# A convolution kernel on TensorE: one of eight row chunks moves its depthwise taps to ScalarE and VectorE

**Profile.** The page is one execution under the profiler, slowest core; times in us unless marked ns, Lnnn a source line. Parts: engine busy times, 40 slices in busy tenths (PEclk is TensorE's granted clock), DMA queues, the critical chain, the costliest instruction groups (busy, mean ns, idle before and its releaser), DMA issues.

```text
span 4083.4 us, 126041 instructions
## 1 busy us (share of the span) xinstructions
PE 4008.7 (98%) x49346; PEld 3123.1 (76%) x49346; DVE 2584.3 (63%) x4571; ACT 2289.5 (56%) x3561; POOL 1402.3 (34%) x1104
## 2 busy tenths in 40 slices
PE   7999999999999999999999999999999999999996
PEld 7999999999999997666666666666666666666662
DVE  7566666666666666566666666666666666665666
ACT  4777777777777774354454454454454454454453
POOL 3111111111111113344444444454454454454442
PEclk9999999999999999999999999999999999999998
DMA  2354444444444445744544544544544544544532
GB/s 66 87 140 131 131 131 131 131 131 132 131 132 131 132 131 141 161 106 100 146 107 96 146 109 95 146 109 95 146 109 99 142 110 100 139 113 100 137 97 62
DMA packets 366623, 487.59 MB, mean 119 GB/s; under 512 B 30304, under 2 KB 292704, under 8 KB 341856
## 3 DMA queue, kind: packets, MB, share of 16 engines
q1 hardware_dynamic: 363504, 484.86, 47.3%
q10 hardware_dynamic: 2928, 0.24, 0.0%
HBM read 350.78 MB, written 134.22 MB: 119 GB/s over the span
## 4 chain that ended last, share of the span: by engine, by line
PE 96%; DVE 3%; ACT 1%; issue 1%; POOL 0%; DMA 0%; DVEq 0%; SPq 0%; ACTq 0%; POOLq 0%
PE bank L890 27%; PE bank L700 19%; PE bank L873 14%; PE bank L692 13%; PE bank L927 6%; PE bank L685 6%; PE bank L909 5%; PE bank L918 5%; PE bank L879 1%; DVE gate L1514 1%; ACT t_gate L1124 0%; DVE gate L1207 0%; ACT rawc L1010 0%; DVE res L1498 0%; DVE stats L1504 0%
## 5 line engine op out<-in xcount | busy, mean ns | idle before, releaser
L890 PE MATMUL bank<-split,w_hi 128*128 128x512 f32 x4608 | 1210.6, 408 | 0.0
L651 POOL TENSOR_TENSOR split<-rawc,split 64x640 fp32r<-64x640 f32 (+1 forms) x512 | 778.7, 1521 | 788.5 <-DVE split L1406 758.4
L890 PEld LDWEIGHTS bank<-split,w_hi 128*128 128x128 f32 x4608 | 835.0, 190 | 189.8 <-issue 19.6
L1273 DVE TENSOR_TENSOR gate<-gate,bank 128x512 f32<-128x512 f32 x1024 | 635.0, 682 | 498.1 <-ACT gate L1033 497.8
L1097 ACT ACTIVATE t_gate<-bank,col_o 64x512 f32<-64x512 f32 x512 | 350.2, 684 | 1022.1 <-PE bank L890 1018.2
L1485 DVE SCALAR_TENSOR_TENSOR gate<-bank,col_o,t_gate 64x512 f32<-64x512 f32 x512 | 380.4, 743 | 810.9 <-ACT t_gate L1097 694.4
L700 PE MATMUL bank<-t_out,gate 128*64 128x67 f32 x24576 | 798.6, 223 | 2.2 <-ACT gate L1042 2.2
L700 PEld LDWEIGHTS bank<-t_out,gate 128*64 128x64 f32 x24576 | 762.5, 136 | 35.4 <-issue 1.5
L692 PE MATMUL bank<-t_out,res 64*128 64x134 f32 x8192 | 774.5, 278 | 2.2 <-DVE gate L1273 2.2
L692 PEld LDWEIGHTS bank<-t_out,res 64*128 64x128 f32 x8192 | 723.9, 187 | 20.2 <-issue 2.3
L606 POOL TENSOR_TENSOR res<-res,rawc 128x512 f32<-128x512 f32 x256 | 266.6, 1041 | 1256.9 <-PE bank L685 1248.5
(11 more groups left out here) (149 smaller groups left out, 2996.7 us busy)
## 6 DMA issues: line engine op xcount, KB each, us to landing
rawc<-l_out SPq DMA_DIRECT2D x192, 576.0 KB, 7.3
res<-in_x SPq DMA_DIRECT2D x256, 256.0 KB, 3.1
l_out<-res SPq DMA_DIRECT2D x256, 256.0 KB, 2.3
stage<-l_out SPq DMA_DIRECT2D x512, 128.0 KB, 3.0
res<-l_out SPq DMA_DIRECT2D x128, 512.0 KB, 6.9
out_y<-t_out SPq DMA_DIRECT2D x256, 256.0 KB, 3.3
rawc<-l_out SPq DMA_DIRECT2D x64, 544.0 KB, 6.4
stage<-in_L_conv_pw_w ACTq DMA_DIRECT2D x4, 32.0 KB, 4.0
```

The lines of the kernel that those rows point to most:

```text
L651: pool.tensor_tensor(low, rawc[lanes, slot, half * HALF_ROWS + lo:half * HALF_ROWS + hi, :], low, ALU.subtract).then_inc(split_done, 1)
L890: mm = nc.tensor.matmul(acc[:, :], w_hi[:, t, :], window(slice(0, P), i % 2, t), start=False, stop=(t == 8), skip_group_check=True)
L1273: nc.vector.tensor_tensor(zc, zc, Z_BANKS[2 * i + c][:, :], ALU.max).then_inc(z_ready, 1)
```

**Timings so far.**

- median of 3 runs: 4083.55 us (4080.85 to 4083.57)
- the profiled execution, its own time: 4085.22 us
- its span: 4083.4 us
- PE busy (TensorE, matmuls): 4008.7 us, 98%
- DVE busy (VectorE): 2584.3 us, 63%
- ACT busy (ScalarE): 2289.5 us, 56%
- POOL busy (GpSimd): 1402.3 us, 34%
- chain that ended last: PE 96%, DVE 3%, ACT 1%
- granted TensorE clock, 1850 to 3990 us: 1.00

**Computes.**

```python
def layer1(x):                          # x: (16, 64, 128, 128) float32
    y = ln2d(x, ln1_w, ln1_b)           # mean and variance over the image, per channel
    y = pw(y, pw1_w, pw1_b)             # pointwise, 64 -> 128 channels
    y = dwconv3(y, dw_w, dw_b)          # 3x3 depthwise, 128 channels, zero padding
    y = y1 * y2                         # simple gate: the two halves of the channels
    s = y.mean(axis=(2, 3), keepdims=True)
    y = y * sigmoid(pw(s, sca_w, sca_b))
    y = pw(y, pw2_w, pw2_b)             # 64 -> 64
    x = x + beta1 * y
    y2 = ln2d(x, ln2_w, ln2_b)
    y2 = pw(y2, pw3_w, pw3_b)           # 64 -> 128
    y2 = simple_gate(y2)
    y2 = pw(y2, pw4_w, pw4_b)           # 64 -> 64
    return x + beta2 * y2
```

**Modification.** The last of a batch's eight row chunks (16 rows) leaves the fused conv, so a batch has 28 slots. For that side chunk, ScalarE normalizes the rows, TensorE does pointwise 1 alone in full float32 (`side_up`, five matmuls in slots 2 to 6), ScalarE takes the result out with the bias and does the first depthwise tap, VectorE does the other eight taps in two halves each (16 operations of 128 x 1024, placed by `TAPS_AT`), and a copy and a multiply per four rows gate it. The feed-forward starts in slot 12, and its last two blocks go over into slots 0 and 1 of the next batch's slots; pointwise 2 writes to banks 5 and 6. A store, a residual load and the statistics of the first batch move with the slots. Chunk numbers count through with seven to a batch.

```diff
+    CONVS = CHUNKS - 1
+    SIDE_ROW = CONVS * CHUNK_ROWS
+    SIDE_ROWS = CHUNK_ROWS // 2 + 1
...
+        side_x = sb("side_x", [P, SIDE_ROWS, W])
+        side_y = sb("side_y", [P, CHUNK_ROWS + 2, W + 2])
+        side_acc = sb("side_acc", [P, CHUNK_ROWS, W])
+        side_t = sb("side_t", [C, 2, N])
+        side_w1 = sb("side_w1", [P, 2, P])
...
-        SLOTS = CHUNKS * BLOCKS
+        SLOTS = CONVS * BLOCKS
         PW2_AT = 1
         LN2_AT = PW2_AT + TAIL // 2
-        FFN_AT = LN2_AT + 4
-        LN1_AT = FFN_AT + TAIL - 4
+        FFN_AT = LN2_AT + 3
+        LN1_AT = SLOTS - 7
+        SPILL = FFN_AT + TAIL + 2 - SLOTS
         SPLIT_AT = SLOTS - BLOCKS
         COEFS_AT = BLOCKS
         PIECES = ((0, 0, 5), (0, 5, PART_ROWS), (1, 0, 5), (1, 5, PART_ROWS))
...
         CONV_BANKS = (bank[0], bank[1], bank[2], bank[7])
         spare = bank[5]
         norm_bank = bank[3]
+        side_bank = bank[4]
+        SIDE_PIECES = ((0, 0, 3), (0, 3, 3), (0, 6, 3), (1, 1, 4), (1, 5, 4))
+        SIDE_AT = 2
+        SIDE_FIRST_AT = SIDE_AT + len(SIDE_PIECES)
+        TAP_ROWS = CHUNK_ROWS // 2
+        SIDE_TAPS = [(t, h) for t in range(1, 9) for h in range(2)]
+        TAPS_AT = {8: 1, 9: 1, 10: 2, 11: 2, 12: 2, 13: 1, 14: 1, 15: 1, 17: 1, 18: 1, 19: 1, 21: 1, 22: 1}
+        SIDE_T_AT = SLOTS - 1 - BLOCKS
+        assert sum(TAPS_AT.values()) == len(SIDE_TAPS)
+
+        def side_window(t, h):
+
+            lo = h * TAP_ROWS + t // 3
+            return side_y[:, lo:lo + TAP_ROWS, t % 3:t % 3 + W]
+
+        def side_half(h):
+
+            return side_acc[:, h * TAP_ROWS:(h + 1) * TAP_ROWS, :]
+
+        def slots_of(conv):
+
+            return range(SLOTS if conv else SLOTS + SPILL)
+
+        def late_bn(i):
+
+            extra = 2 * TAIL - SLOTS
+            return range(2 * i, 2 * i + 2) if i < extra else range(i + extra, i + extra + 1)
 
         def part_rows(c, half):
 
             lo = 1 if c == 0 and half == 0 else 0
-            hi = PART_ROWS - 1 if c == CHUNKS - 1 and half == 1 else PART_ROWS
-            return lo, hi
+            return lo, PART_ROWS
 
...
+            def load_side(b):
+
+                if b > 0:
+                    sp.wait_ge(side_up_done, b * len(SIDE_PIECES))
+                    sp.sem_inc(sp_waited, 1)
+                for s in range(2):
+                    row = SIDE_ROW - 1 + s * (SIDE_ROWS - 1)
+                    sp.dma_start(side_x[64 * s:64 * s + 64, :, :],
+                                 l0_out[b * C:(b + 1) * C, row:row + SIDE_ROWS, :]).then_inc(side_landed, 16)
 
...
+                if b == 0:
+                    load_side(0)
+                for c in range(CONVS):
+                    if conv and c + 2 < CONVS:
+                        load_chunk(b, c + 2)
+                    elif nxt and c + 2 >= CONVS:
+                        load_chunk(b + 1, c + 2 - CONVS)
+
+                    if b == 0:
+                        for n in [m for i in range(c * BLOCKS, (c + 1) * BLOCKS) for m in late_bn(i)]:
+                            load_stage(EARLY + n // TAIL, n % TAIL)
+                    if c == 0 and b > 1:
+                        store_out(b - 2, 6)
+                        load_res(b - 1, 2)
+                        store_out(b - 2, 7)
+                        load_res(b - 1, 3)
+                    elif c == 0 and b == 1:
+                        load_res(0, 2)
+                        load_res(0, 3)
+                    if c == 2 and nxt:
+                        load_side(b + 1)
                     if c == 4:
-                        stores(0)
+                        stores(0, 1)
                     if c == 5:
-                        stores(1, 2)
+                        stores(2)
                         residuals(0)
+                        stores(3)
                     if c == 6:
-                        stores(3, 4)
+                        stores(4)
                         residuals(1)
-                    if c == 7:
-                        stores(5, 6)
-                        residuals(2)
-                stores(7)
-                residuals(3)
+                        stores(5)
+                if not conv:
+                    stores(6, 7)
 
...
-                if i == SLOTS - 1:
-                    nc.tensor.matmul(acc[:, N - W:N], corr_part[:, :], edge_bottom[:, :],
-                                     start=False, stop=False, skip_group_check=True)
...
-                elif not (isinstance(b, int) and b == 0):
-                    pe.wait_ge(sum_ready, b * TAIL - 1 + k)
-                nc.tensor.matmul(bank[3 + k % 2][:, :], wbd2_b[:, :], gate[:, j * N:(j + 1) * N], start=True,
+                elif b > 0:
+                    pe.wait_ge(gate2_ready, b * TAIL)
+                nc.tensor.matmul(bank[5 + k % 2][:, :], wbd2_b[:, :], gate[:, j * N:(j + 1) * N], start=True,
                                  stop=True).then_inc(pw2_done, 1)
...
+                if j == 0:
+                    pe.wait_ge(side_y_ready, min(b + 2, B) * len(SIDE_PIECES))
...
+            def side_up(b, p):
+
+                half, lo, n = SIDE_PIECES[p]
+                at = b * len(SIDE_PIECES) + p
+                if p == 0:
+                    pe.wait_ge(side_normed, b + 1)
+                    if b > 1:
+                        pe.wait_ge(sum_ready, (b - 1) * TAIL)
+                if at > 0:
+                    pe.wait_ge(side_y_ready, at)
+                nc.tensor.matmul(side_bank[:, 0:n * W], side_w1[:, half, :], side_x[:, lo:lo + n, :], start=True,
+                                 stop=True).then_inc(side_up_done, 1)
+
             def batch(b, conv, tail, nxt):
-                for i in range(SLOTS):
+                for i in slots_of(conv):
                     if tail and i == LN2_AT + 2:
                         swap_stats(b - 1)
                     def between():
                         if tail and i == 0:
 
                             pe.wait_ge(gtot_ready, b)
-                            if not (isinstance(b, int) and b == 1):
-                                pe.wait_ge(gate2_ready, (b - 1) * TAIL)
-                            nc.tensor.matmul(spare[:, 4:5], wsca[:, :], gtot[:, :], start=True,
+                            if b > 1:
+                                pe.wait_ge(sum_ready, (b - 2) * TAIL + TAIL - 2)
+                            nc.tensor.matmul(side_bank[:, 4:5], wsca[:, :], gtot[:, :], start=True,
                                              stop=True).then_inc(sca_done, 1)
 
                     if conv:
...
                             mm = nc.tensor.matmul(norm_bank[:, 8 + o:9 + o], wbd3[:, o, :], ln2ab[:, 1:2],
                                                   start=True, stop=True)
                         mm.then_inc(b3_done, 1)
+                    if tail and i == PW2_AT:
+                        pe.wait_ge(w2_ready, b)
+                    if b > 1 and i < SPILL:
+                        ffn_block(b - 2, i + SLOTS - FFN_AT)
                     if tail and PW2_AT <= i < LN2_AT:
-                        if i == PW2_AT:
-                            pe.wait_ge(w2_ready, b)
                         for j in range(2):
                             pw2_block(b - 1, 2 * (i - PW2_AT) + j)
                     if isinstance(b, int) and b == 0 and i == COEFS_AT:
...
                     if isinstance(b, int) and b == 1 and i == PW2_AT + 1:
 
                         swap_first(2, EARLY, B)
+                    if conv and 0 <= i - SIDE_AT < len(SIDE_PIECES):
+                        side_up(b, i - SIDE_AT)
...
+            def side_norm(b):
+
+                act.wait_ge(side_landed, b * 32 + 32)
+                flat = side_x[:, :, :].rearrange("p r w -> p (r w)")
+                nc.scalar.activation(flat, flat, ACT.Identity, bias=ln1ab[:, 1:2],
+                                     scale=ln1ab[:, 0:1]).then_inc(side_normed, 1)
+
+            def side_out(b, p):
+
+                half, lo, n = SIDE_PIECES[p]
+                act.wait_ge(side_up_done, b * len(SIDE_PIECES) + p + 1)
+                if p == 0 and b > 0:
+                    act.wait_ge(side_tapped, b * len(SIDE_TAPS))
+                row = half * (SIDE_ROWS - 1) + lo
+                nc.scalar.activation(side_y[:, row:row + n, 1:W + 1],
+                                     side_bank[:, 0:n * W].rearrange("p (r w) -> p r w", w=W), ACT.Identity,
+                                     bias=col_o[:, 1:2]).then_inc(side_y_ready, 1)
+
+            def side_tap_first(b):
+
+                act.wait_ge(side_y_ready, (b + 1) * len(SIDE_PIECES))
+                if b > 0:
+                    act.wait_ge(side_gated, b * BLOCKS)
+                for h in range(2):
+                    nc.scalar.activation(side_half(h), side_window(0, h), ACT.Identity, bias=col_o[:, 0:1],
+                                         scale=dwc[:, 0:1]).then_inc(side_first, 1)
+
+            def side_shift(b, k):
+
+                n = b * BLOCKS + k
```

(108 more changed lines are left out.)

15 lines of the change are left out of this document (3 added, 12 removed).

**After the run.** Slower: a run takes 1.3% more time than it did.

The change makes the kernel slower: 4134.16 us (median of 4 runs, 4131.85 to 4136.43) against 4082.57 us, a ratio of 1.0128 with a 95% interval of 1.0114 to 1.0141. The profiled execution has a span of 4131.7 us and a mean granted TensorE clock of 0.976, where it was 0.995.

What follows compares the result with a forecast made beforehand. The prediction took TensorE as the limit where the change acts: 4083 us less 171 saved gives 3912, and 105 us of waits bring it to likeliest 4015 us, range 3930 to 4060.

Steps and rivals of the forecast that it cites:

- 105 us of waits: TensorE waits around slots 12 and 13: 7 us a batch over fifteen batches, 105 us lost of the 171.
- 171 us that TensorE saves: Sixteen batches lose four slots each, 237 us, and 3 us of bottom-edge matmuls; float32 side-chunk work adds 69 us.
- The two large waits: TensorE waits 2.5 to 3 us in slot 12, then about 5 us more for the first feed-forward gate.
- The other waits: VectorE behind also in slots 22 to 27 and at the batch's turn, where casts and gates meet.
- its sentence on the other side: Strongest way to slower: with over 11 us of waits a batch, 4100 us; slower had chance 0.05.
- its own 3912 us: Kernel time by TensorE alone: 4083 - 171 = 3912 us.

**Why the prediction was wrong.**

The prediction was 4015 us, faster with a chance of 0.92; the kernel takes 4134.16 us against 4082.57, slower by 1.3%.

**The step that failed.** The prediction took 105 us of waits, 7 us in each of fifteen batches, off the 171 us that TensorE saves, and put everything else at nothing. The waits that it priced were there, and so was the saving. What it left out outweighed the 66 us that this leaves: matmuls at a lower clock around the waits (3.1 us a batch), smaller waits elsewhere (2.7 us a batch), and a first batch that gained nothing instead of 10.7 us.

**Main cause.** The sixteen taps (a tap is one of the nine products of the depthwise conv, here on 1024 elements a partition) make VectorE, which works in program order, late with the gates that TensorE waits for. With each tap cut to 8 of its 1024 elements the kernel took 4025.09 us: the taps' elements cost 109 us, and without them the kernel was 58 us faster than before. The worst place is between the weights of pointwise 3 (the first step of the feed-forward) and the first feed-forward gate, where four taps of 5.4 us in all stand in line. With these four and the two just ahead of them moved elsewhere the kernel took 4099.3 us, and with the weights and the bias of pointwise 3 made earlier as well, 4072.13 us: 62 us came back by order alone. Making the weights and the bias early was worth 27 us there and 1.8 us with the shortened taps (4023.27 us), which suggests that the order matters mainly through the taps; what order does not give back stays in small waits wherever the taps are put. A wait of 2.8 us a batch ahead of the first pointwise 3, and the clock behind it, exist without the taps' work. The feed-forward that now starts a slot earlier, before its weights are ready, is the likely cause; that was not tried by itself.

**What TensorE saves: right.** The prediction took 3.7 us for a slot and 4.3 us a batch for the new pointwise 1, 10.7 us a batch in all. A batch went from 152.6 to 155.7 us. The trace has 10.0 us of waits in it on average and, by the mean busy time of a matmul of each kind against before, 3.1 us from the lower clock (252 high ones at 0.267 for 0.263 us, 252 low ones at 0.135 for 0.130, 96 of pointwise 3 at 0.169 for 0.161). 155.7 - 10.0 - 3.1 = 142.6, and 152.6 - 10.7 = 141.9: the saving is there to within 0.7 us, which stays without a name. The kernel with matmuls of constants in the waits, whose clock did not fall there, gives the same by another way: 153.6 us a batch, less 4.3 us of waits and 7.0 us of those matmuls, is 142.3.

**The two large waits: right.** For the weights of pointwise 3 in slot 12, and for the first feed-forward gate in slot 13, 2.5 to 3 and about 5 us were forecast, 7 us a batch; 2.8 and on average 4.6 us are in the trace, 7.3 us. The tap was taken at 1.2 us, and took 1.38 on average.

**The clock: left out.** The prediction ended each wait where the next matmul began. But in eleven of fifteen batches the granted clock fell from 1.00 to 0.50, that is from 2.4 to 1.2 GHz, after 2.8 us without work, and it was low again behind the second wait. In one of the worse batches the nine high matmuls between the waits took 3.89 for 2.37 us, pointwise 3 took 1.65 for 0.97, the low matmuls 4.07 for 2.32 and the next high ones 2.60 for 2.37, together 4.2 us; the average over all batches is 3.1. What lies between the waits only shortens the second one, so the cost of its own is less: with matmuls of constants run in the waits the clock stayed at 1.00 and the kernel took 4105.31 us, 29 us less.

**The other waits: named, and given too little weight.** The prediction put slots 22 to 27 and the turn of the batch into its sentence on the other side, "with over 11 us of waits a batch the time would be 4100 us", and gave slower a chance of 0.05. Its sum is off: by its own 3912 us, 11 us in each of fifteen batches make 4077 us, still below the time before, and 4100 us takes 12.5. There are 1.38 us in slot 25, 0.70 at the turn, and 0.31 and 0.32 in slots 17 and 21: 2.7 us a batch. With the 7.3 us, the 3.1 us of the clock and the 0.7 us without a name that is 13.8 us a batch, more than the 10.7 saved.

**The first batch: counted as a gain.** It runs without a feed-forward, and a full 10.7 us was booked for it. Its last reduction stands at 1699.94 us, and stood at 1699.45. TensorE waits there 0.85 and 2.6 us for ScalarE to take out the pointwise 1 of the chunk that left the fused conv, 2.3 us for a chunk's split and 2.4 us for the last reduction (1.8 before), and the granted clock is at 0.91 in two stretches of 20 us that had 1.00.

**The sum.** 15 batches x (13.8 - 7.0) = 102 us, the first batch 11 us, the end 1 us: 114 of the 119 us between 4015 and 4134. No step that the forecast priced was far off; it took the two waits of a batch at their own length and everything else as free, and the 171 us of saving less the 105 of waits left too little room for that.

**What stays open.** That ScalarE's chunk norm in slot 10 delays the weights (the gate of slot 11 comes out of the bank after it) is read from the trace and was not tried, and neither was the change with the feed-forward's start put back to slot 13. How much of the rest in slot 25 is VectorE standing behind GpSimd was not separated either.

**What to carry to other kernels.**

Work that leaves the limiting engine for one that is 63% busy isn't free because it fits on average: ask for each wait of the limiting engine which in-order work now stands ahead of its release, and place the new work behind that release. Moving it then brings back only a part: here 62 us, with two other operations made earlier as well, where the taps cost 109. The likely reason is that an engine that had 1 to 3 us between its jobs loses that slack everywhere. And price a wait on TensorE with the matmuls that follow it: a wait of 2.8 us was followed in eleven of fifteen batches by nine matmuls that took 3.4 to 3.9 us instead of 2.37.

**What the runs showed of the hardware that was not expected.**

VectorE stands still behind GpSimd in operations that read two operands from SBUF. In the run with 8-element taps, VectorE and GpSimd (timeline, start us, us):

```profile
2815.59 1.47 POOL L716 TENSOR_TENSOR split<-rawc,split 64x640 fp32r<-64x640 f32 x1
...
2815.77 1.31 DVE L1667 SCALAR_TENSOR_TENSOR side_acc<-side_y,dwc,side_acc 128x8 f32<-128x8 f32 x1
```

An operation on 8 elements, 0.22 us in the median of 192, took 1.31 us and ended at 2817.08, when GpSimd's ended at 2817.06. The side gates (the multiply on the chunk that left the conv), 0.69 us when GpSimd is idle, take 1.25 us on average and up to 1.85. The full taps take 1.20 to 1.29 us where no GpSimd instruction overlaps them, and up to 2.10 us where one does. The old gates of the same size, which read one operand from PSUM, stay at 0.74 us. The Trainium skill, "SBUF — State Buffer", section "Who interferes with whom", states that a VectorE instruction with two SBUF inputs contends with a GpSimd instruction that reads SBUF. Its section "Summary: rules for kernel authors" adds that the second one to issue is then blocked entirely until the first ends. These rows agree with both.

TensorE's clock does not answer to a wait in the same way every time. Behind the wait of 2.8 us eleven of fifteen batches of the change were slow; with 8-element taps all were. In the three runs whose wait in slot 12 was 1.1 to 1.3 us, the nine matmuls behind it took 2.35 to 2.38 us in 44 of 45 batches and 3.58 us in one. And with the taps moved and the weights and the bias early, the wait of 1.87 us in slot 20 was followed by high matmuls of 3.4 to 3.9 us in six batches and of 2.35 to 2.37 us in nine; with the taps moved alone, the same wait was followed by slow ones in two batches of fifteen.
